# A decoder layer on eight cores: the scan's skip term is added by VectorE instead of by TensorE, and one routing stands ahead of the first expert evictions

## The chip, the cores and the metric

The kernel runs as one program on the 8 cores of a Trainium2 chip. Time is device microseconds of the slowest core. A core has TensorE (PE in the rows, its weight loads PEld), VectorE (DVE), ScalarE (ACT), GpSimd (POOL) and SyncE (SP), which here issues all transfers; each works through its own queue in order, and they wait for each other by semaphores. PSUM has eight banks of 512 fp32 columns.

## What is computed

One decoder layer over x of 4 batches, 1024 tokens and 256 channels: a selective scan ("mamba"), cross attention over 154 context rows, then a block with causal attention and a mixture of 8 experts. The change is in the scan's output and in the mixture's routing:

```python
a_mod = sigmoid(x_in @ A_proj_w + A_proj_b)            # x_in = silu(...), 512 channels, 16 states
def step(h, inp):
    a_t, b_t, c_t, x_t = inp
    h = a_t[:, :, None] * a_base * h + b_t[:, None, :] * x_t[:, :, None]
    y_t = einsum('bdn,bn->bd', h, c_t)
y = liquid_scan(x_in, a_mod, a_base, B_in, C_in)
y = (y + D * x_in) * silu(z)                           # D * x_in is the skip term
return residual + y @ out_proj_w
...
logits = h2 @ Wr + br
kmask = logits >= top_k(logits, 2)[0][..., -1:]
w = softmax(where(kmask, logits, -inf), axis=-1)       # the routing
mid = gelu(einsum('bsd,edf->bsef', h2, e_w1) + e_b1)   # exact gelu, 8 experts, 1024 wide
eo = einsum('bsef,efd->bsed', mid, e_w2) + e_b2
moe = einsum('bse,bsed->bsd', w, eo)
```

## The kernel before

Two cores share a batch. The even core (tiles named `early_`) takes the first 5 tiles of 128 tokens, the odd core (`late_`) the last 3; since the scan and the keys need everything before them, the odd core scans all 8 tiles, in four quarters of 256 tokens, and it is the slower of the two. `decoder_layer` writes both; everything below is the odd core's.

The order of all instructions is fixed when the kernel is built. `Plan` simulates four engine clocks with tables of costs (`PE_US`, `OUT_US`, `WORK_US`) and weaves several streams into one list of items (`plan.items`); each engine's program then walks that list. Where the planned TensorE would idle, `stay_busy` inserts filler products into a bank that is free (`busy`, L1763 and L1768); their number comes from the planned gap.

**The scan.** For a quarter q, `m_in`, `m_z`, `m_A` and `m_bc` project the tokens; `m_decay` on VectorE makes running products of decays in `F` and `zx` (double-buffered over quarters), in four stages: near, ends, over, far. After `m_decay` the tile `zx` holds x_in divided by the decays and `F` the decays up to each token; `m_fold` multiplies `F` by silu(z). Then the quarter's 512 channels go in two groups p = 0, 1 of 256 channels: `m_U` (L1440) projects to states, `m_scan` (L2220) scans over chunks on VectorE, `m_H` (L1870) copies the states on ScalarE, `m_J` (L1452) transposes them on TensorE, ScalarE copies that to `JT` (L1878), and `m_y` makes the output y of the group in one PSUM bank: for each of 2 blocks of 128 channels, products of `JT` with `CJ` (L1467, what comes from earlier chunks) and of `zT` with `Gm` (L1471, what comes from the same chunk), and a product of a diagonal matrix of D with `zx` (L1473, the skip term; `diag_D` is made by ScalarE once, L1813). VectorE's eviction `m_y` (L2233) multiplies `F` by that bank; the skip term may be added before since `zx` carries the inverse of the same decay. `m_out` (L1485) multiplies `F` by the output weights and waits for both evictions of the quarter; VectorE adds it to `X` (L2240).

In the queues the order of one quarter is: m_y of group 0, m_J of group 1, fillers, m_y of group 1, fillers, m_out. VectorE has between the two scans the stage "near" of the next quarter's decays, between the two evictions the stage "ends", and behind the second eviction the stages "over" and "far".

**The routing and the mixture.** Behind the last attention, `join_mixture` makes h2 and the logits (L1684, L1685). `route` (VectorE L2423 to L2437, with an Exp on ScalarE, L1947) makes the weights `WT`, `w_turn` (L1694) transposes them, VectorE copies them (L2446), `e_bias` (L1704) multiplies them by the second bias. Meanwhile the stream `mixture` runs the experts in 64 steps n: `up` (L1731, 6 products of 384 columns), Gelu by ScalarE (L1964), `mid` by VectorE (a cast L2463 and a difference L2465), and with a lag of 2 steps `down` (L1747, 6 products). ScalarE must load another function table whenever it turns from Gelu to Exp or back. The weights' pieces are cast by ScalarE (L1953) and GpSimd (L2585) as the steps go on.

## Time and profile before

| | us |
|---|---|
| median of 3 runs | 639.49 (638.71 to 641.66) |
| the profiled execution, whole | 639.77 |
| its span on its slowest core (core 3, odd) | 638.4 |
| spans of the odd cores 1, 3, 5, 7 | 637.1, 638.4, 634.5, 633.2 |
| spans of the even cores 0, 2, 4, 6 | 612.9, 614.6, 610.7, 606.5 |
| mean granted TensorE clock of core 3 | 0.930 |
| PE, DVE, ACT, POOL busy on core 3 | 571.7, 389.6, 247.3, 138.8 |

The profiled execution is 1.4 us longer than its span and 0.3 us over the median. In the rows a number at the start is microseconds from the span's start; "x16" behind a product of fp32 means 8 instructions, since each is two passes with a weight load each. A bracket "[4.99 <-PE late_PS L1473]" is the idle time of that engine just before, and who ended it. The granted clock is 1.00 at 2.4 GHz and 0.50 at 1.2 GHz.

### The profile page before, as it was taken

What the parts mean: (1) busy time and instruction counts of PE and PEld (TensorE: products, weight loads), DVE (VectorE), ACT (ScalarE), POOL (GpSimd) and SP (SyncE); (2) the same over time, 40 slices, a digit from 0 to 9 for tenths busy, and PEclk for the clock granted to TensorE, in tenths of its full rate; (3) what the DMA queues carried; (4) which work ended last, traced back from release to release, by engine and by line L of the source; (5) the groups of instructions that cost most, each with busy time, mean ns of one, the idle gap of its engine ahead of it and who ended that gap; (6) DMA issues with size and microseconds to landing.
All of it is one profiled execution on the core that took longest, in us unless ns stands there. A gap on an engine that the chain in (4) does not pass through costs nothing.

```text
span 638.4 us, 8496 instructions; the slowest of 8 cores (606.5 to 638.4 us)
## 1 busy us (share of the span) xinstructions
PE 571.7 (90%) x3260; PEld 393.0 (62%) x3260; DVE 389.6 (61%) x768; ACT 247.3 (39%) x470; POOL 138.8 (22%) x113
## 2 busy tenths in 40 slices
PE   4598899999969987789898989788899999999997
PEld 0477678787747743334434524333336899999996
DVE  1896653875785473876825497166515666666664
ACT  0342313222111065665440206735461555555531
POOL 0233203123041002311001000000000566566630
PEclk9697999999998995996989968979798999999999
DMA  2620100000024005212100620305000244544410
GB/s 67 204 63 7 29 29 2 1 1 1 1 60 97 1 26 166 60 32 74 51 0 1 168 55 0 69 1 135 0 3 0 80 145 144 145 144 142 132 29 25
DMA packets 32738, 38.15 MB, mean 60 GB/s; under 512 B 7649, under 2 KB 25644, under 8 KB 32684
## 3 DMA queue, kind: packets, MB, share of 16 engines
q1 hardware_dynamic: 32687, 37.51, 21.0%
q8 instruction: 28, 0.46, 0.3%
q14 instruction: 23, 0.19, 0.1%
HBM read 33.11 MB, written 4.38 MB: 59 GB/s over the span
## 4 chain that ended last, share of the span: by engine, by line
PE 53%; DVE 19%; ACT 4%; issue 2%; DMA 1%; POOL 1%; DVEq 0%
PE late_PS L1747 10%; PE late_PS L1731 10%; DVE late_mx L2291 6%; PE late_PS L1639 6%; PE late_PS L1617 3%; PE late_PS L1768 3%; PE late_PS L1586 3%; PE late_PS L1319 2%; PE late_PS L1650 2%; ACT late_pt L1924 2%; PE late_PS L1485 2%; PE late_PS L1602 2%; DVE late_oT L2320 1%; PE late_PS L1440 1%; DMA late_w_in<-in_L_ffn_e_w 1%
## 5 line engine op out<-in xcount | busy, mean ns | idle before, releaser
L2585 POOL TENSOR_TENSOR late_w<-late_w_in,late_w 128x512 fp32r<-128x512 f32 x64 | 82.2, 1287 | 95.6 <-ACT late_w L1953 95.6
L2291 DVE TENSOR_REDUCE late_mx<-late_PS 128x2 f32<-128x308 f32 (+3 forms) x112 | 75.6, 732 | 39.6 <-PE late_PS L1590 26.3
L1924 ACT ACTIVATE late_pt<-late_PS 128x384 f32<-128x384 f32 (+3 forms) x192 | 81.3, 520 | 45.7 <-PE late_PS L1617 31.6
L1731 PE MATMUL late_PS<-late_h,late_w 128*128 128x384 f32 x384 | 78.4, 340 | 0.0
L1747 PE MATMUL late_PS<-late_mid,late_w 128*128 128x384 f32 x384 | 77.1, 336 | 0.6 <-DVE late_mid L2465 0.5
L1731 PEld LDWEIGHTS late_PS<-late_h,late_w 128*128 128x128 f32 x384 | 68.8, 191 | 0.6 <-issue 0.6
L1747 PEld LDWEIGHTS late_PS<-late_mid,late_w 128*128 128x128 f32 x384 | 67.0, 188 | 1.7 <-DVE late_mid L2465 1.2
L2463 DVE CAST late_mid<-late_PS 128x384 fp32r<-128x384 f32 x64 | 35.6, 557 | 47.2 <-ACT late_PS L1964 47.1
L1964 ACT ACTIVATE late_PS<-late_PS,late_eb 128x384 f32<-128x384 f32 x64 | 35.5, 555 | 66.0 <-PE late_PS L1731 65.9
L1586 PE MATMUL late_PS<-late_keys,late_qs 96*128 96x154 bf16 (+1 forms) x224 | 47.9, 326 | 11.7 <-DVE late_mx L2291 7.2
L1617 PE MATMUL late_PS<-late_qs,late_keys 99*128 99x384 bf16 (+3 forms) x192 | 52.6, 362 | 6.3 <-ACT late_pt L1924 4.5
L2320 DVE RECIPROCAL late_oT<-late_PS 128x512 f32<-128x512 f32 (+1 forms) x6 | 18.5, 3090 | 47.7 <-PE late_PS L1650 47.7
L1617 PEld LDWEIGHTS late_PS<-late_qs,late_keys 99*128 99x128 bf16 (+1 forms) x192 | 18.8, 109 | 39.1 <-issue 13.8
L1953 ACT CAST late_w<-late_w_in 128x512 fp32r<-128x512 f32 x64 | 39.2, 613 | 8.4 <-DMA late_w_in<-in_L_ffn_e_w 8.0
L1912 ACT CAST late_qs<-late_PS 3x1024 bf16<-3x1024 f32 (+1 forms) x24 | 22.0, 933 | 48.0 <-PE late_PS L1602 47.6
L2514 POOL TENSOR_TENSOR late_sc<-late_sc,late_half 128x4 f32<-128x4 f32 (+1 forms) x3 | 3.8, 1260 | 163.7 <-DVE late_sc L2389 140.9
L1586 PEld LDWEIGHTS late_PS<-late_keys,late_qs 96*128 96x128 bf16 x224 | 16.7, 104 | 36.8 <-DVE late_mx L2291 18.5
L1768 PE MATMUL late_PS<-late_ident_bf 128*128 128x512 bf16 x161 | 38.0, 383 | 0.0
L2465 DVE TENSOR_TENSOR late_mid<-late_PS,late_mid 128x384 fp32r<-128x384 f32 x64 | 35.7, 557 | 2.2
L1763 PE MATMUL late_PS<-late_ident_bf 128*128 128x512 bf16 x126 | 30.9, 379 | 0.0
L2552 POOL TENSOR_TENSOR late_W<-late_K,late_w_mamba 128x512 f32<-128x512 f32 x16 | 19.4, 1232 | 46.6 <-DVE late_V L2220 46.6
L1768 PEld LDWEIGHTS late_PS<-late_ident_bf 128*128 128x128 bf16 x161 | 15.5, 98 | 21.3 <-issue 4.0
(257 smaller groups left out, 896.1 us busy)
## 6 DMA issues: line engine op xcount, KB each, us to landing
late_w_in<-in_L_ffn_e_w SPq DMA_DIRECT2D x64, 256.0 KB, 3.2
late_xq_store<-late_parts SPq DMA_DIRECT2D x4, 384.0 KB, 2.7
late_qs<-late_xq_store SPq DMA_DIRECT2D x8, 192.0 KB, 3.6
late_k_store<-late_parts SPq DMA_DIRECT2D x4, 384.0 KB, 2.5
late_keys<-late_k_store SPq DMA_DIRECT2D x8, 192.0 KB, 3.6
late_shares<-late_w_store SPq DMA_DIRECT2D x8, 192.0 KB, 3.6
late_w_mamba<-in_L_attn_in_proj_w SPq DMA_DIRECT2D x1, 1024.0 KB, 8.5
late_w_mamba<-in_L_attn_A_proj_w SPq DMA_DIRECT2D x1, 1024.0 KB, 6.8
```

Of the source, the lines that this page charges most:

```text
L1586: m = nc.tensor.matmul(banks(use)[:, base + c0:base + c1], queries(s, n, slice(0, ROWS))[:, j, t * P:(t + 1) * P], keys(s, n, j, c0, c1)[0 ...
L1617: m = nc.tensor.matmul(banks(use)[0:ksz, base + a:base + w], keys(s, n, j, k0, k0 + ksz)[0:STACKED], queries(s, n, slice(0, STACKED))[:, j ...
L1639: m = nc.tensor.matmul(gathered(s, n)[32 * j:32 * j + rows_of, a:w], (va_x, va)[s][0:ksz, i, n % G // 2, j, r:r + rows_of], pt[0:ksz, slot ...
L1731: m = nc.tensor.matmul(banks(use)[:, i * w:(i + 1) * w], w1[:, load % 2, k, a, f * P:(f + 1) * P], h2[:, k, bb, c0:c0 + w], start=(k == 0 ...
L1747: m = nc.tensor.matmul(banks(use)[:, k * stride:k * stride + w], w2[:, load % W2S, f, a, k * P:(k + 1) * P], mid[:, n % (LAG + 1), bb, i * ...
L1768: nc.tensor.matmul(PS[:, uses[key].bank, :], ident_bf[:], ident_bf[:, 0:1].to_broadcast([P, BANK]), start=True, stop=True)
L1924: nc.scalar.activation(pt[0:ksz, index % PTS, j0 % 2:j0 % 2 + per, a:w], banks(use)[0:ksz, 0:per * w].rearrange("p (j k) -> p j k", j=per) ...
L1953: nc.scalar.copy(piece_to(load, i, 0), piece_from(load, i)).then_inc(hi_made, 1)
L2291: nc.vector.tensor_reduce(mx[:, unit(s, n) % 2, t, j0:j0 + per], src, AX.X, ALU.max).then_inc(evicted["dve"], 1)
L2463: middle.step(nc.vector.tensor_copy(hi, gelu))
L2465: nc.vector.tensor_tensor(lo, gelu, hi.bitcast(F32), ALU.subtract).then_inc(evicted["dve"], 1)
L2585: nc.gpsimd.tensor_tensor(piece_to(load, i, 1), piece_from(load, i), piece_to(load, i, 0).bitcast(F32), ALU.subtract).then_inc(lo_made, 1)
```

## The change

`m_y` on TensorE loses the diagonal product, `diag_D` and its four ScalarE activations are gone, and with them the semaphore `diag_made`. VectorE's eviction becomes three instructions: for each of the group's two blocks, `zx` = `zx` times D plus the PSUM block, in place (`scalar_tensor_tensor`, D as a scalar for each partition), a wait for both, and `F` = `F` times `zx`. A wait in `decay_near` goes, since m_out of the same quarter comes later anyway. The planner's price of `m_y` becomes 3.25 on TensorE and 1.5 on VectorE. In `mixture`, the first item `mid` (n = 0) of a half that is the last one waits until as many routings are planned as there are halves; on the odd core there is one half, on the even core the condition never holds.

```diff
-         "m_U": 1.8, "m_J": 0.95, "m_y": 3.7, "m_out": 3.6, ...
+         "m_U": 1.8, "m_J": 0.95, "m_y": 3.25, "m_out": 3.6, ...
-          "m_U": 1.45, "m_J": 1.0, "m_y": 0.7, "m_out": 0.7, ...
+          "m_U": 1.45, "m_J": 1.0, "m_y": 1.5, "m_out": 0.7, ...
...
         done = self.work("dve", WORK_US["route"], "route", h)
+        self.done["routed"] += 1
...
                 done = self.clock.run("act", 0.1 + 0.6 * scale, self.uses["up", n].filled)
+                if n == 0 and half == len(share.halves) - 1:
+                    yield 0.0, self.after_done(("routed", half + 1))
                 self.add("mid", n)
...
-                        nc.tensor.matmul(banks(use)[:, at:at + P], zT[:, t, d0:d0 + P],
-                                         Gm[:, t, :], start=False, stop=False, skip_group_check=True)
-                    m = nc.tensor.matmul(banks(use)[:, k * TQ:(k + 1) * TQ], diag_D[:, p * KP + k, :],
-                                         zx[:, q % 2, p * KP + k, :], start=False, stop=True, skip_group_check=True)
+                        m = nc.tensor.matmul(banks(use)[:, at:at + P], zT[:, t, d0:d0 + P],
+                                             Gm[:, t, :], start=False, stop=True, skip_group_check=True)
...
-                    if name == "bc":
-                        for k in range(KI):
-                            m = nc.scalar.activation(diag_D[:, k, :], ident[:], ACT.Identity, scale=w_m["Dw"][:, k:k + 1])
-                        m.then_inc(diag_made, 1)
...
-                    wait_full("m_y", q - 2, KI // KP - 1)
...
-                nc.vector.tensor_tensor(F, F, banks(use)[:, 0:KP * TQ], ALU.mult).then_inc(evicted["dve"], 1)
+                for k in range(KP):
+                    y = zx[:, q % 2, p * KP + k, :]
+                    own.step(nc.vector.scalar_tensor_tensor(y, y, w_m["Dw"][:, p * KP + k:p * KP + k + 1],
+                                                            banks(use)[:, k * TQ:(k + 1) * TQ], ALU.mult, ALU.add))
+                own.settle()
+                nc.vector.tensor_tensor(F, F, flat(zx[:, q % 2, ks_, :]), ALU.mult).then_inc(evicted["dve"], 1)
```

**Place 1, TensorE, the end of m_y of group 1 and m_out in the first quarter, before** (`late_zx,late_diag_D` is the skip term, `late_ident_bf` the fillers, `late_w_mamba,late_F` m_out):

```order
L1467 MATMUL late_PS<-late_CJ,late_JT 128x64 x2
L1471 MATMUL late_PS<-late_Gm,late_zT 128x128
L1473 MATMUL late_PS<-late_zx,late_diag_D 128x256
L1763 MATMUL late_PS<-late_ident_bf 128x512 x4
L1485 MATMUL late_PS<-late_w_mamba,late_F 128x256 x8
```

and now:

```order
L1468 MATMUL late_PS<-late_CJ,late_JT 128x64 x2
L1472 MATMUL late_PS<-late_Gm,late_zT 128x128
L1762 MATMUL late_PS<-late_ident_bf 128x512 x8
L1484 MATMUL late_PS<-late_w_mamba,late_F 128x256 x8
```

The product is gone at each of the 16 places, and the planner puts 8 fillers for 4 ahead of m_out, here and in the second quarter; in the fourth it puts 1 where there was none. The rest of TensorE's order in the scan stands as it was.

**Place 2, VectorE, from the second scan of the first quarter on, before** (`late_V<-late_W` is the scan, `late_F<-late_F,late_PS` the eviction, behind it the decays of the next quarter):

```order
L2220 SCALAR_TENSOR_TENSOR late_V<-late_W,late_V 128x1056
L2224 COPY late_carry<-late_V 128x32
L2233 TENSOR_TENSOR late_F<-late_F,late_PS 128x512
L2142 TENSOR_TENSOR late_zx<-late_zx,late_decay 128x128
L2143 TENSOR_TENSOR late_F<-late_F,late_decay 128x128
```

and now:

```order
L2214 SCALAR_TENSOR_TENSOR late_V<-late_W,late_V 128x1056
L2218 COPY late_carry<-late_V 128x32
L2229 SCALAR_TENSOR_TENSOR late_zx<-late_zx,late_w_mamba,late_PS 128x256 x2
L2232 TENSOR_TENSOR late_F<-late_F,late_zx 128x512
L2136 TENSOR_TENSOR late_zx<-late_zx,late_decay 128x128
L2137 TENSOR_TENSOR late_F<-late_F,late_decay 128x128
```

Three instructions stand where one stood; nothing else moves.

**Place 3, TensorE at the routing, before** (`late_h,late_w` is up, `late_mid,late_w` down, `late_ident,late_WT` w_turn, `late_bcs_BG_CG 128x256` e_bias):

```order
L1731 MATMUL late_PS<-late_h,late_w 128x384 x18
L1747 MATMUL late_PS<-late_mid,late_w 128x384 x6
L1694 MATMUL late_PS<-late_ident,late_WT 8x128 x3
L1731 MATMUL late_PS<-late_h,late_w 128x384 x6
L1747 MATMUL late_PS<-late_mid,late_w 128x384 x6
L1704 MATMUL late_PS<-late_bcs_BG_CG 128x256 x3
```

and now:

```order
L1730 MATMUL late_PS<-late_h,late_w 128x384 x12
L1693 MATMUL late_PS<-late_ident,late_WT 8x128 x3
L1730 MATMUL late_PS<-late_h,late_w 128x384 x6
L1746 MATMUL late_PS<-late_mid,late_w 128x384 x6
L1703 MATMUL late_PS<-late_bcs_BG_CG 128x256 x3
```

Ahead of the transposed weights stand two steps of up instead of three steps of up and one of down; ahead of e_bias, three of up and one of down instead of four and two.

**Place 4, VectorE at the routing, before** (`late_lg` to `late_WT` is the routing, `late_mid` the experts' evictions):

```order
L2415 COPY late_lg<-late_PS 128x24
L2463 CAST late_mid<-late_PS 128x384
L2465 TENSOR_TENSOR late_mid<-late_PS,late_mid 128x384
L2423 MAX late_top<-late_lg 128x8 x3
...
L2437 TENSOR_TENSOR late_WT<-late_ex,late_sm 128x24
L2463 CAST late_mid<-late_PS 128x384
```

and now:

```order
L2414 COPY late_lg<-late_PS 128x24
L2422 MAX late_top<-late_lg 128x8 x3
...
L2436 TENSOR_TENSOR late_WT<-late_ex,late_sm 128x24
L2462 CAST late_mid<-late_PS 128x384
L2464 TENSOR_TENSOR late_mid<-late_PS,late_mid 128x384
```

The first mid stands behind the routing instead of ahead of it; two mids stand ahead of the copy of the turned weights (L2446) as before. On ScalarE the Exp moves one place, ahead of the first cast of a piece; on SyncE the store of the turned weights moves ahead of one of the pieces' transfers.

## Rows read from the trace of the kernel before

**Rows 1.** The page's chain that ended last, by engine.

```profile
PE 53%; DVE 19%; ACT 4%; issue 2%; DMA 1%; POOL 1%; DVEq 0%
```

**Rows 2.** Who ended VectorE's idle time before its eviction L2233: releaser, us, times.

```profile
  PE late_PS L1473: 24.1, 7
```

**Rows 3.** The chain, second quarter: start us, us, what.

```profile
128.41 0.43 PE late_PS L1473 x2
...
130.62 0.87 PE late_PS L1763 x4
```

**Rows 4.** Timeline, first quarter: start us, us, engine, line, instruction, idle before it.

```profile
89.34 0.69 DVE L2233 TENSOR_TENSOR late_F<-late_F,late_PS 128x512 f32<-128x512 f32 x1 [2.92 <-PE late_PS L1473]
...
90.17 3.71 PE L1485 MATMUL late_PS<-late_w_mamba,late_F 128*128 128x256 f32 x16
```

**Rows 5.** Timeline, second and third quarter.

```profile
124.61 1.09 PE L1452 MATMUL late_PS<-late_ident,late_J 128*128 128x128 f32 x8 [0.53 <-ACT late_J L1870]
...
167.92 1.09 PE L1452 MATMUL late_PS<-late_ident,late_J 128*128 128x128 f32 x8 [0.96 <-ACT late_J L1870]
...
173.76 1.88 PE L1319 MATMUL late_PS<-late_xT,late_Wq_x 128*128 128x512 f32 x4
...
175.48 3.63 PE L1485 MATMUL late_PS<-late_w_mamba,late_F 128*128 128x256 f32 x16
```

**Rows 6.** Timeline, fourth quarter.

```profile
214.35 0.85 PE L1586 MATMUL late_PS<-late_keys,late_qs 96*128 96x154 bf16 x10
214.55 0.69 DVE L2233 TENSOR_TENSOR late_F<-late_F,late_PS 128x512 f32<-128x512 f32 x1 [5.04 <-PE late_PS L1473]
...
215.29 3.73 PE L1485 MATMUL late_PS<-late_w_mamba,late_F 128*128 128x256 f32 x16
```

**Rows 7.** Timeline, VectorE instructions of the new ones' shapes.

```profile
201.50 0.41 DVE L2330 TENSOR_TENSOR late_bo_x<-late_bo_x,late_PS 128x256 f32<-128x256 f32 x1
201.82 0.41 DVE L2330 TENSOR_TENSOR late_bo_s<-late_bo_s,late_PS 128x256 f32<-128x256 f32 x1
...
237.79 0.69 DVE L1294 TENSOR_TENSOR late_full<-late_full,late_parts 128x512 f32<-128x512 f32 x1
```

**Rows 8.** Timeline at the start, VectorE beside GpSimd.

```profile
30.63 5.81 DVE L2021 TENSOR_TENSOR late_ucols<-late_cmask,late_pwU 128x64 f32<-128x64 f32 x2
```

**Rows 9.** Window of the second quarter: us, PE, PEld, DVE, ACT, POOL busy, clock, DMA, GB/s.

```profile
121.00:137.00 16.00, 15.45 (x96) 12.01 (x96) 11.46 (x27) 3.36 (x5) 0.00 (x0) 1.00 0.00 0
```

**Rows 10.** Timeline at the routing.

```profile
494.02 0.56 ACT L1964 ACTIVATE late_PS<-late_PS,late_eb 128x384 f32<-128x384 f32 x1 [2.80 <-PE late_PS L1731]
...
495.13 1.28 ACT L1947 ACT_TABLE_LOAD   x1
...
495.68 0.29 DVE L2423 MAX8 late_top<-late_lg 128x8 f32<-128x8 f32 x3
...
496.78 0.22 ACT L1947 ACTIVATE late_ex<-late_lg 128x24 f32<-128x24 f32 x1 [0.37 <-DVE late_lg L2428]
...
497.68 0.18 DVE L2437 TENSOR_TENSOR late_WT<-late_ex,late_sm 128x24 f32<-128x24 f32 x1
...
501.14 0.55 DVE L2446 COPY late_bcs_BG_CG<-late_PS 8x384 f32<-8x384 f32 x1
...
503.23 1.32 PE L1731 MATMUL late_PS<-late_h,late_w 128*128 128x384 f32 x6
```

**Rows 11.** The chain in the experts' stage: start us, us, what.

```profile
560.46 1.04 PE late_PS L1731 x6
```

**Rows 12.** Windows in the attention, columns as in rows 9.

```profile
317.00:320.00 3.00, 1.37 (x22) 1.00 (x24) 1.98 (x3) 0.78 (x4) 0.00 (x0) 1.00 0.38 131
320.00:324.00 4.00, 3.79 (x23) 1.21 (x14) 0.00 (x0) 3.98 (x7) 0.00 (x0) 1.00 0.00 0
368.00:371.00 3.00, 2.09 (x13) 0.83 (x12) 3.00 (x4) 0.00 (x0) 0.00 (x0) 1.00 0.90 222
372.00:375.00 3.00, 2.63 (x10) 0.82 (x9) 3.00 (x4) 0.00 (x0) 0.00 (x0) 0.50 0.00 0
```

More of the change, by code:

```diff
@@ L149 @@
 PE_US = {"o_bias": 0.9, "m_turn": 0.5, "m_in": 3.6, "m_z": 3.1, "m_bc": 1.45, "m_A": 5.9, "m_rep": 1.3, "m_G": 0.6, "m_zT": 1.0,
-         "m_U": 1.8, "m_J": 0.95, "m_y": 3.7, "m_out": 3.6, "x_turn": 1.0, "s_turn": 1.0, "r_turn": 0.5, "x_ctx": 0.35, "split": 1.65,
+         "m_U": 1.8, "m_J": 0.95, "m_y": 3.25, "m_out": 3.6, "x_turn": 1.0, "s_turn": 1.0, "r_turn": 0.5, "x_ctx": 0.35, "split": 1.65,
          "values": 0.9, "neg_rows": 0.55, "spread": 1.35, "o_proj": 1.0, "logits": 1.55, "w_turn": 0.45, "e_bias": 0.95, "up": 1.42, "down": 1.42,
@@ L154 @@
 OUT_US = {"o_bias": 0.4, "m_turn": 0.85, "m_in": 1.05, "m_z": 1.05, "m_bc": 0.36, "m_A": 1.6, "m_rep": 1.75, "m_G": 0.5, "m_zT": 1.0,
-          "m_U": 1.45, "m_J": 1.0, "m_y": 0.7, "m_out": 0.7, "x_turn": 1.25, "s_turn": 1.55, "r_turn": 0.85, "x_ctx": 0.43, "split": 0.7,
+          "m_U": 1.45, "m_J": 1.0, "m_y": 1.5, "m_out": 0.7, "x_turn": 1.25, "s_turn": 1.55, "r_turn": 0.85, "x_ctx": 0.43, "split": 0.7,
           "values": 0.45, "neg_rows": 1.0, "spread": 2.45, "merge": 1.2, "o_proj": 0.7, "logits": 0.12, "w_turn": 0.37, "e_bias": 0.64, "back": 0.64}
@@ L380, in __init__ @@
         self.rows_ready, self.pv_ready, self.stored, self.fetched = {}, {}, {}, {}
-        self.done = {of: 0 for of in ("first", "rows", "keys", "second", "raw", "end", "mixture", "early", "prepared")}
+        self.done = {of: 0 for of in ("first", "rows", "keys", "second", "raw", "end", "mixture", "early", "prepared", "routed")}
         self.h2_ready = {}
@@ L1460, in m_y @@
                 wait_free(pe, use)
-                pe.wait_ge(diag_made, 1)
                 for k in range(KP):
```

3 lines of the change are left out of this document (1 added, 2 removed).

## The prediction

> **What bounds the kernel now.** I read the spans of the cores first: the odd cores take 633 to 638 us, the even ones 607 to 615, so only what the odd cores do counts, and an even core would have to lose over 20 us to matter. The chain that ended last on core 3 runs through TensorE for 53% of the span and through VectorE for 19% [rows 1]. So a product that goes is worth its time only where TensorE itself is late at that place; where it waits for VectorE or ScalarE right behind, the time is swallowed. That must be read quarter by quarter in the scan, where the change is, and once more at the routing. In the attention between them nothing is changed, and in the expert stage nothing from the fifth step on.
>
> **What a diagonal product costs.** In the chain it takes 0.43 us (two passes) [rows 3]; two of them per m_y make 0.87 us, eight m_y make 6.9 us of TensorE. In the stretches at half clock more stands in the rows, but such a stretch ends at a time of its own, so what is taken out is worth its time at full clock. The four ScalarE activations and their semaphore go at 32 us; nobody waits for them in the trace, I cost them at nothing: ScalarE's next work there waits for TensorE. The wait taken out of the decays is already fulfilled by a later one: nothing.
>
> **What the new eviction costs.** No row shows it, so from its neighbours: two VectorE instructions of 128x256 with a PSUM source start 0.32 us apart and last 0.41; one of 128x512 with both sources in SBUF lasts 0.69 [rows 7]. That makes 0.32 + 0.41 + 0.04 (the wait between them) + 0.69 = 1.46 us, where one of 0.69 stood [rows 4]: +0.77 us, eight times. The lower bound is +0.41 (only one instruction of 128x256 more), the upper +1.1 (both at full length and longer waits). I take 0.77, since the rows have just these shapes.
>
> **Where the eviction is on the path.** VectorE was idle before 7 of the 8 evictions until TensorE's last diagonal product had ended, 24.1 us in all [rows 2]. So the eviction starts 0.87 us earlier each time, and the question is what waits behind it.
>
> *First quarter.* The m_J behind the first m_y starts with no wait, so 0.87 goes. The longer eviction there ends when the old one ended (0.87 less, 0.77 more), and the decays behind it keep their time. The second m_y gives another 0.87; m_out waits for its eviction (evicted from 89.34, m_out at 90.17 [rows 4]), so 0.77 comes back. Sum: -0.97. The fillers there become 8 for 4; four take 0.87 us [rows 3], eight 1.74, against 1.80 from the last product to m_out (0.20 to the eviction's start, 1.46, 0.14 to m_out), so they end just in time and cost nothing; with a shorter eviction they would set m_out's start, which is why a cheap eviction gains next to nothing more here.
>
> *Second quarter.* m_J had waited 0.53 us for ScalarE's copy of the states [rows 5], behind VectorE's scan: the first 0.87 only lengthens that wait. Second m_y: -0.87 + 0.77 = -0.10.
>
> *Third quarter.* m_J had waited 0.96 us [rows 5]: nothing again. Behind the second m_y stand the four products of the query split, 1.72 us from their start at 173.76 to m_out at 175.48 [rows 5], and the eviction starts 0.2 after the former and now takes 1.46: 1.66 plus a handover, just covered. So the 0.87 comes whole: -0.87. The first, longer eviction pushes the stage "ends" and the copy of xT behind it by 0.77; the split needs xT, which would be there 1 us before.
>
> *Fourth quarter.* m_J follows at once, 0.87; the second gives 0.87, and m_out waits for the eviction (end of the products 214.51, eviction from 214.55, m_out 215.29 [rows 6]), the key products between cover only what they covered before: +0.77. Sum: -0.97.
>
> The scan gives 0.97 + 0.10 + 0.87 + 0.97 = **2.9 us**, less than half of the 6.9 that is taken off TensorE. Behind it VectorE's and TensorE's work in the attention shifts as a whole.
>
> **GpSimd's share of the new instruction.** The third new instruction has both sources in SBUF, which the old one had not. How such a one can fare is shown at the start: two of 64 columns took 5.81 us [rows 8] while GpSimd made the weights' low parts. In the second quarter's window GpSimd is busy for 0.00 of 16 us [rows 9], and in the other quarters its last work before an eviction likewise ended over 4 us earlier, so I cost this at nothing. The Trainium skill (SBUF — State Buffer, section "SBUF: two separate sides") has VectorE and GpSimd take a shared pair of ports as an exclusive lock, also for a VectorE instruction with two SBUF inputs beside a GpSimd one that reads SBUF, the later one blocking whole. By that rule the change is exposed wherever the two meet; the trace agrees at the start, and the sum by it would be the same as long as they do not meet.
>
> **The routing.** Before, the first mid went ahead of the routing: Gelu at 494.02, mid, MAX at 495.68, Exp at 496.78, weights at 497.68 [rows 10]. Now VectorE has MAX and its followers done at once, and ScalarE turns to Exp right behind the first Gelu: 494.58, the table load of 1.28, Exp at 495.90, which is 0.88 earlier; so are the weights (done at 496.98) and w_turn (497.03). But TensorE has only two steps of up ahead of them, and idles from about 495.4 to 497.03, where it did a third step and the first down. Behind: w_turn 0.75, the third up and the first down 1.04 each [rows 11] (its mid now made from 497.0 to 498.2, in time), that is 499.86; e_bias must wait for the copy of the weights, which stands behind two mids, the second of which waits for the second Gelu (ScalarE: Exp, a cast of 0.61, the table load of 1.28, Gelu from 498.0): copy from 499.75 to 500.3, where it was 501.14 [rows 10]. e_bias 500.35 to 501.84, the fourth up and the second down to 503.92. Before, that state was reached at 503.23 [rows 10]: **+0.7 us**. From both sides: the idle times alone give +0.4; a stretch at half clock behind the new idle time would make it +2.0 (below). Behind it the experts' steps run without a gap, so it is not won back. The store of the turned weights and the pieces' transfers come some steps before they are needed: nothing.
>
> **The sum.** -2.9 + 0.7 = -2.2 us. The profiled execution of 639.77 (span 638.4) would be 637.6, and from the median of 639.49 it is **637.3 us**.
>
> **The rivals.**
>
> *The clock falls at the routing.* Speaks for it: TensorE idles 1.6 us in one piece, and the turned weights are small. In the attention a stretch with 2.09 of 3.00 us busy was followed by one at 0.50; but one with 1.37 of 3.00 was followed by full clock [rows 12], which speaks against it. If it falls, about 1.3 us of the work up to 501.8 is lost: 638.6. The Trainium skill (TensorE: Matmul & The Clock Gate, section "What's actually happening") has the clock throttled by default and released by activity; that speaks for this rival, at the same price.
>
> *A half-clock stretch goes, or the routing costs nothing.* Everything behind the scan comes 3 us earlier, and a stretch at 0.50 as from 372 to 375 [rows 12] may then find other work before it; each such one is worth up to 1.7 us. With it 635.6; without the routing's loss 636.6.
>
> *VectorE becomes the bound.* If the evictions were late everywhere (VectorE's chain scan, eviction, decays is long, and two of four m_J waited for it already), nothing of TensorE's 6.9 us would be left and eight times 0.77 would be added: 639.5 + 6.2 + 0.7 = 646.4, slower than before. It decides from where an eviction lasts over 1.46 + 2.2 / 3 = 2.2 us, since three of them stand bare ahead of an m_out; a single meeting with GpSimd would do that to one. Against it: the 24.1 us of idle time before the evictions.
>
> **How the numbers follow.** The forecast 0.56; the clock at the routing 0.14; a stretch gone or no loss 0.22; VectorE the bound, wholly or in part, 0.08. With the bounds of the eviction (+0.41 gains at most 0.3 in the fourth quarter, +1.1 loses 0.33 in three or four places) the forecast's own range is 636.3 to 638.7. The range over all is **635.2 to 640.3**. About 0.5%, 3.2 us, is what a measurement of this kernel can tell from no change: faster by more (under 636.3) takes most of the third case and the low edge of the first, 0.25; slower by more (over 642.7) most of the last, 0.05; the same 0.70.
>
> **What would show it.** The new eviction as 0.41, 0.41, 0.69 with 1.46 from first start to end; m_J still waiting in the second and third quarter, by some 1.4 and 1.8 us; m_out 1.0, 1.1, 1.9 and 2.9 us earlier than before, quarter by quarter, relative to the start of the scan; MAX before the first mid, a TensorE gap of 1.6 us ahead of w_turn, and e_bias about 1.4 us earlier but the fifth up 0.7 later in relation to the first. Wrong it would be if m_out of the second or third quarter moved by more than its terms, if an eviction took over 2 us, or if the attention between 219 and 491 changed its own length by more than 1 us.

## The result and the profile after

The changed kernel takes 643.53 us (median of 20 runs), the kernel before 639.82 beside it: ratio 1.0052, 95% interval 1.0035 to 1.0068. The forecast was 637.3 with a range of 635.2 to 640.3. The change makes the kernel slower by about 3.5 us where a gain of 2.2 was forecast. A second comparison gave 1.0047 (1.0024 to 1.0069). Ratios, intervals and means over executions leave out those in which all cores of a die ran at a lower clock and some per cent longer (1 of 20 here), a slow state that the kernel before has as well. The profiled execution took 642.88 us, its span is 641.5 on core 3.

The chain that ended last in the kernel after, by engine:

```profile
PE 54%; DVE 19%; ACT 3%; issue 2%; DMA 1%; POOL 1%; SPq 1%; DVEq 0%
```

It is the chain of [rows 1] over again, so the kernel has no new bound as a whole. What differs stands in three places. The first is the eviction. Timeline of the third quarter, core 3 after (start us, us, engine, line, instruction, idle before it), VectorE:

```profile
167.11 0.87 DVE L2229 SCALAR_TENSOR_TENSOR late_zx<-late_zx,late_w_mamba,late_PS 128x256 f32<-128x256 f32 x2
168.01 0.69 DVE L2232 TENSOR_TENSOR late_F<-late_F,late_zx 128x512 f32<-128x512 f32 x1
168.62 0.39 DVE L2136 TENSOR_TENSOR late_zx<-late_zx,late_decay 128x128 f32<-128x128 f32 x1
```

The eviction lasts from 167.11 to 168.70 (168.01 + 0.69), 1.59 us, where 1.46 was forecast. VectorE still waits for TensorE ahead of most of them (who waited for whom, us in total, times, the longest; core 3 after; [rows 2] before):

```profile
DVE late_zx L2229 <- PE late_PS L1472: 17.3, 6, 5.0
```

So VectorE did not become the bound of the scan. The second place is TensorE in the same quarter:

```profile
164.70 1.04 PE L1493 MATMUL late_PS<-late_ident,late_tokens 128*128 128x128 f32 x8
167.93 1.09 PE L1454 MATMUL late_PS<-late_ident,late_J 128*128 128x128 f32 x8 [2.18 <-ACT late_J L1865]
168.85 2.14 PE L1762 MATMUL late_PS<-late_ident_bf 128*128 128x512 bf16 x5
...
174.27 1.88 PE L1321 MATMUL late_PS<-late_xT,late_Wq_x 128*128 128x512 f32 x4
176.12 1.13 PE L1484 MATMUL late_PS<-late_w_mamba,late_F 128*128 128x256 f32 x4
```

and the windows of that stretch (PE, PEld, DVE, ACT, POOL busy, granted clock, DMA, GB/s):

```profile
167.00:170.00 3.00, 2.08 (x12) 1.39 (x13) 2.81 (x9) 1.82 (x2) 0.00 (x0) 0.84 0.00 0
170.00:173.00 3.00, 3.00 (x17) 2.64 (x15) 1.98 (x5) 0.07 (x1) 0.00 (x0) 0.59 0.00 0
```

The wait ahead of m_J is 2.18 us instead of 0.96 [rows 5], as forecast and a little more. Behind it the five fillers take 2.14 us instead of 1.25, since the clock has fallen to half (1.2 GHz): m_out starts 8.19 us behind m_J, where it was 7.56 before. The kernel before had full clock here on all four odd cores; the changed one has it on the other three (6.83 us), and on core 7 the second quarter shows the same fall (8.31 us for 6.92).

The third place is the routing. Timeline, core 3 after:

```profile
492.87 3.86 PE L1730 MATMUL late_PS<-late_h,late_w 128*128 128x384 f32 x12
...
496.71 0.22 ACT L1942 ACTIVATE late_ex<-late_lg 128x24 f32<-128x24 f32 x1
...
497.51 1.26 POOL L2584 TENSOR_TENSOR late_w<-late_w_in,late_w 128x512 fp32r<-128x512 f32 x1 [11.46 <-ACT late_w L1948]
497.60 1.21 DVE L2436 TENSOR_TENSOR late_WT<-late_ex,late_sm 128x24 f32<-128x24 f32 x1
...
498.87 0.82 PE L1693 MATMUL late_PS<-late_ident,late_WT 128*8 128x128 f32 x6 [2.15 <-DVE late_WT L2436]
...
507.12 1.20 PE L1730 MATMUL late_PS<-late_h,late_w 128*128 128x384 f32 x6
```

and its windows:

```profile
495.00:498.00 3.00, 1.72 (x6) 1.21 (x4) 0.94 (x4) 2.95 (x5) 0.49 (x1) 0.71 0.00 0
498.00:500.00 2.00, 1.13 (x8) 0.84 (x9) 1.97 (x4) 1.82 (x3) 0.86 (x2) 1.00 0.54 135
500.00:504.00 4.00, 4.00 (x15) 3.50 (x14) 2.56 (x5) 1.09 (x2) 2.46 (x2) 0.57 0.23 69
```

Three things are to be seen. Exp comes early, as the change wants. The last product of the routing, 0.18 us long before [rows 10], takes 1.21 and ends 0.04 us behind GpSimd's product, which began 0.09 ahead of it. And TensorE, idle for 2.15 us ahead of w_turn, falls back to half clock soon after it has resumed. The fifth up stands 14.25 us behind the first (507.12 less 492.87). Before, the first up stood at

```profile
491.70 4.84 PE L1731 MATMUL late_PS<-late_h,late_w 128*128 128x384 f32 x18
```

and the fifth at 503.23 [rows 10], 11.53 behind. The difference is 2.7 us, where 0.7 was forecast. The attention changed on this core as well: from the last m_out to the first up core 3 takes 278.8 us, where it took 276.4; the other three odd cores take 276.2 to 276.3.

**The scan in quarters.** Taken from the starts of m_J and m_out in the timelines of the four odd cores (us, cores without a half-clock stretch in the interval; they agree within 0.03):

| from the quarter's first m_J to m_out | before | after | difference | forecast |
|---|---|---|---|---|
| first | 8.59 + 6.82 | 7.72 + 6.87 | -0.82 | -0.97 |
| second | 6.47 + 6.88 | 6.47 + 6.92 | +0.04 | -0.10 |
| third | 7.78 + 7.56 | 8.14 + 6.83 | -0.37 | -0.87 |
| fourth | 5.78 + 6.73 | 4.92 + 6.77 | -0.82 | -0.97 |

The first number of a pair runs to the second m_J, the second from there to m_out. The first quarter's pair of after is from cores of later runs with the same scan, as all four cores of this execution had a stretch there. The sum is -2.0 us where -2.9 was forecast.

### The profile page after: what moved, and what is told of

Read it like the earlier page. It is cut to its first block, busy times and chain, and to the rows that moved or that the text cites. A ratio compares the mean times of both kernels' runs of the same rounds, so it can differ in the third digit from the quotient of the medians.

```text
span 641.5 us, 8461 instructions; the slowest of 8 cores (607.6 to 641.5 us)
## 1 busy us (share of the span) xinstructions
PE 571.4 (89%) x3237; PEld 392.3 (61%) x3237; DVE 397.0 (62%) x784; ACT 246.7 (38%) x466; POOL 139.0 (22%) x113
## 4 chain that ended last, share of the span: by engine, by line
PE 54%; DVE 19%; ACT 3%; issue 2%; DMA 1%; POOL 1%; SPq 1%; DVEq 0%
PE late_PS L1746 11%; PE late_PS L1730 11%; DVE late_mx L2290 6%; PE late_PS L1638 5%; PE late_PS L1767 3%; PE late_PS L1616 3%; PE late_PS L1585 3%; PE late_PS L1321 2%; PE late_PS L1649 2%; PE late_PS L1484 2%; PE late_PS L1601 2%; PE late_PS L1762 1%; DVE late_oT L2319 1%; ACT late_pt L1919 1%; PE late_PS L1468 1%
## 5 line engine op out<-in xcount | busy, mean ns | idle before, releaser
L1767 PE MATMUL late_PS<-late_ident_bf 128*128 128x512 bf16 x161 | 38.1, 383 | 0.0
L1762 PE MATMUL late_PS<-late_ident_bf 128*128 128x512 bf16 x135 | 33.9, 387 | 0.0
L1638 PE MATMUL late_PS<-late_pt,late_va_or_context 128*17 128x384 f32 (+5 forms) x256 | 27.0, 491 | 2.8 <-ACT late_pt L1919 2.8
```

The lines of the kernel that those rows point to most:

```text
L1638: m = nc.tensor.matmul(gathered(s, n)[32 * j:32 * j + rows_of, a:w], (va_x, va)[s][0:ksz, i, n % G // 2, j, r:r + rows_of], pt[0:ksz, slot ...
L1762: nc.tensor.matmul(PS[:, 7, :], ident_bf[:], ident_bf[:, 0:1].to_broadcast([P, BANK]), start=True, stop=True)
L1767: nc.tensor.matmul(PS[:, uses[key].bank, :], ident_bf[:], ident_bf[:, 0:1].to_broadcast([P, BANK]), start=True, stop=True)
```

## The experiments

The theory, A in what follows: the scan gives about 2 us; the routing takes 2.7 and not 0.7, through GpSimd's hold and the clock; and the wider wait ahead of m_J lets the clock fall. The rivals: the skip term itself does harm (on VectorE, or in the attention), or the routing costs what was forecast.

**1. The parts apart.** The kernel before against itself (control), and each part alone (skip_only, route_only):

> The kernel before, unchanged, beside itself: ratio 1.000 within its interval. It is here for the odd cores' spans and granted clocks over many executions, of which only one was at hand. If the changed kernel lost by its own order of work, the control's odd cores lose 41 to 43 us to half clock on average, against 44.5 in the changed kernel; if that was only which stretches an execution happens to meet, the control loses 44 to 45 as well.

> The skip term on VectorE alone, the routing as before. Theory A (the scan gives about 2 us, the routing takes it back and more): 637.5 to 638.5, ratio 0.996 to 0.998, the way from the first step of up to the end 146.5 us on each odd core as before. Theory B (the skip term itself does harm, through the evictions or through what half-clock stretches it shifts into the attention): 640 to 642.5, ratio 1.001 to 1.005, with the loss between the last m_out and the first up.

On the changed kernel:

```diff
-        self.done["routed"] += 1
...
-                if n == 0 and half == len(share.halves) - 1:
-                    yield 0.0, self.after_done(("routed", half + 1))
```

> The routing ahead of the first mid alone, the skip term on TensorE as before. Theory A: 642.5 to 643.5, ratio 1.004 to 1.006: the fifth step of up 2.6 us later in relation to the first, one more stretch at half clock from 7 to 11 us behind the first up on each odd core, and VectorE's last product of the routing 1.2 us long where it was 0.18. Theory B: the routing costs what was forecast, 0.7 us, ratio 1.000 to 1.002.

On the kernel before:

```diff
+        self.done["routed"] += 1
...
+                if n == 0 and half == len(share.halves) - 1:
+                    yield 0.0, self.after_done(("routed", half + 1))
```

Measured: control 1.0006 (0.998 to 1.0032); skip term alone 0.9995 (0.9966 to 1.0025); routing alone 1.004 (1.0013 to 1.0068). The routing costs what theory A said, about 2.6 us in the ratio (the interval allows 0.8 to 4.4), and VectorE's last product takes 1.21 us. One part of that expectation missed: half clock behind the gap came on three of the four odd cores and not on core 5, though its gap is as long:

```profile
496.42 0.82 PE L1697 MATMUL late_PS<-late_ident,late_WT 128*8 128x128 f32 x6 [2.15 <-DVE late_WT L2440]
```

```profile
498.00:501.00 3.00, 2.91 (x15) 2.19 (x13) 2.15 (x4) 1.09 (x2) 2.02 (x2) 1.00 0.09 19
```

The skip term alone does not give the 2 us: its ratio was forecast at 0.996 to 0.998 by theory A and at 1.001 to 1.005 by theory B, and it lies between. Its trace shows a part of the reason: the way from the second m_J to m_out in the third quarter is 6.83 us on two odd cores and 8.15 on the other two. That is 0.7 us for an average core; the interval of 1.9 us to either side does not tell whether more is missing. On this chip all kernels, the control too, also had long stretches of the experts' stage at a third level, as these windows of the control's core 1 show:

```profile
510.00:514.00 4.00, 4.00 (x25) 4.00 (x24) 2.07 (x5) 2.19 (x4) 2.43 (x3) 1.00 0.50 164
516.00:524.00 8.00, 8.00 (x43) 8.00 (x42) 5.74 (x11) 3.27 (x6) 4.85 (x4) 0.81 0.54 158
```

That makes the comparison of losses useless: the control's odd cores lose 47.0 us to a lower clock on average, where the expectation had 41 to 45. So the control was repeated (below).

**2. The routing's last product.** One source in SBUF instead of two (unlocked):

> The changed kernel, but the weights' last product (exponentials times reciprocal sums, 128x24) as three instructions with a scalar per row, so that VectorE reads one source in SBUF instead of two. If it was held 1.0 us by GpSimd's product that begins 0.1 us ahead of it, the three take under 0.3 us in all, w_turn comes 0.9 us earlier (5.1 us behind the first up instead of 6.0) and the ratio falls by 0.001 to 0.0015 against the changed kernel's 1.0052; if the half-clock stretch is due to a gap of this length, it goes too, and another 0.002. If it was not GpSimd, the three together still take 1.2 us or end when GpSimd's product ends, and nothing changes.

```diff
-                nc.vector.tensor_tensor(WT[:, share.at[h]:share.at[h] + tiles], weight,
-                                        sm[:, 1, 0:tiles].unsqueeze(2).to_broadcast([P, tiles, E]),
-                                        ALU.mult).then_inc(wt_made, 1)
+                for t in range(tiles):
+                    m = nc.vector.tensor_scalar(WT[:, share.at[h] + t], ex[:, t], sm[:, 1, t:t + 1], None, ALU.mult)
+                m.then_inc(wt_made, 1)
```

Measured: 1.0025 (0.9999 to 1.0051), and no release. Timeline of its core 5, VectorE, then GpSimd:

```profile
499.31 1.47 DVE L2437 TENSOR_SCALAR late_WT<-late_ex,late_sm 128x8 f32<-128x8 f32 x3
```

```profile
499.21 1.26 POOL L2584 TENSOR_TENSOR late_w<-late_w_in,late_w 128x512 fp32r<-128x512 f32 x1 [11.56 <-ACT late_w L1948]
```

The three instructions end 0.3 us behind GpSimd's product and not ahead of it; the first takes 1.20 us, the other two 0.22 each. So TENSOR_SCALAR, with a single source in SBUF, is held as well. The Trainium skill (VectorE: DVE Perf Modes, section "What auto-detection actually checks") has the engine take its two-port mode 2x_2P when a single source and the result are in SBUF and their sizes fit; by that rule it can be held like an instruction with two sources, and the trace agrees. It is not so for every instruction with one source: the three MAX8 of the kernel before [rows 10] lie wholly beside a product of GpSimd and take 0.15 to 0.16 us each, as without one. Here the hold was then avoided in time (piece_later):

> The changed kernel, but ScalarE casts the piece of the next expert's weights behind the second Gelu instead of ahead of it, so GpSimd's product of it begins 1.9 us later. If VectorE's last product of the routing was held by GpSimd's, it takes 0.18 us again, w_turn starts 5.0 to 5.3 us behind the first up instead of 6.0, and e_bias 9.2 to 9.5 behind it. Whether the half-clock stretch behind stays is open: theory C (the length of TensorE's gap decides) has it gone on most odd cores, ratio 1.000 to 1.002; theory D (the low share of work from the first up on decides, as it fell there even on cores that were early) has it on most, 1.003 to 1.004.

```diff
-                for i in range(at * PIECES // len(of_load), (at + 1) * PIECES // len(of_load)):
-                    self.piece(load + 1, i)
+                first_piece = at * PIECES // len(of_load)
+                if n == 1 and half == len(share.halves) - 1:
+                    first_piece = 0
+                if not (n == 0 and half == len(share.halves) - 1):
+                    for i in range(first_piece, (at + 1) * PIECES // len(of_load)):
+                        self.piece(load + 1, i)
```

Measured: 1.0008 (0.9987 to 1.003), as theory C had it. Its core 1, VectorE:

```profile
494.00 0.18 DVE L2440 TENSOR_TENSOR late_WT<-late_ex,late_sm 128x24 f32<-128x24 f32 x1
```

The product takes 0.18 us again, w_turn stands 4.6 to 5.3 us behind the first up (5.6 to 6.4 in the changed kernel) and e_bias 8.4 to 9.1, earlier than expected. That GpSimd's product was what held VectorE is shown by this. The gap ahead of w_turn is 1.1 to 1.5 us, and on three of four odd cores all is at full clock behind it; on the fourth, core 5, the half clock of the first steps lasts until 7.7 us behind the first up.

**3. The clock at the routing.** The hold left in, the gap filled (filled8):

> The changed kernel with 8 filler products, 1.7 us at full clock, in TensorE's gap ahead of w_turn. If the half-clock stretch behind the gap costs what the changed kernel loses there beyond the order of its work (1.3 of 2.6 us), it is gone on all odd cores, e_bias starts 9.3 to 9.6 us behind the first up instead of 10.4 to 10.9, and the ratio is 0.002 lower than the changed kernel's, at 1.002 to 1.003. If not, w_turn and e_bias stay at 6.0 and 10.4 or later.

```diff
         idle = start - self.pe_end
+        if key[0] == "w_turn" and key[1] == self.share.halves[-1]:
+            self.items.insert(-1, ("busy", 8, key))
-        if self.spare and idle >= IDLE:
+        elif self.spare and idle >= IDLE:
```

Measured: 1.0019 (1.0001 to 1.0037). Windows of its core 3, where w_turn starts at 499.80:

```profile
500.00:504.00 4.00, 3.92 (x22) 3.01 (x20) 3.46 (x7) 1.86 (x4) 2.20 (x2) 1.00 0.16 54
```

The clock stays at full (2.4 GHz) on all four odd cores, and e_bias stands 9.25 to 9.47 us behind the first up, as expected; the ratio lies at the lower edge of what was expected. The runs together split the routing's cost. Start of the fifth Gelu behind the first up, us, cores 1, 3, 5, 7:

| kernel | | mean |
|---|---|---|
| before | 12.87, 12.89, 12.87, 12.45 | 12.77 |
| changed | 15.45, 15.49, 15.61, 15.89 | 15.61 |
| changed, gap filled (filled8) | 14.38, 14.19, 14.34, 14.26 | 14.29 |
| changed, piece later | 13.49, 13.33, 14.03, 13.72 | 13.64 |
| changed, piece later and fillers (best_after) | 13.34, 13.06, 13.31, 13.26 | 13.24 |

From the last row to the first, the new order itself costs 0.5 us; GpSimd's hold 1.0 (14.29 less 13.24); the clock 1.3 (15.61 less 14.29). Together 2.8. The clock's part is borne out by two cores with the hold and the unfilled gap on which the clock did not fall behind it: core 5 of route_only has its fifth Gelu at 14.08, core 1 of unlocked at 14.25. Over the four executions with that gap unfilled (changed twice, route_only, unlocked) it was at half clock on 14 of 16 odd cores, with the gap filled on none of four.

**4. The wait ahead of m_J.** Fillers in the second and third quarter's wait, the routing as before (gap_filled), and all three remedies in the changed kernel (best_after):

> The skip term on VectorE and the routing as before, and 4 and 8 filler products more ahead of the second m_J of the second and the third quarter, where TensorE waits 1.4 and 2.2 us for ScalarE's copy. Theory A (these waits, which grew by 0.87 us, let the clock fall in some executions): the way from the second m_J to m_out is 6.92 us in the second and 6.83 in the third quarter on all four odd cores, where 2 of 4 took 8.15 without the fillers; ratio 0.997 to 0.999. Theory B (the fall has nothing to do with the waits): 1 or 2 of 4 odd cores take 8.15 again, ratio as without them, 0.9995.

```diff
         idle = start - self.pe_end
+        if key[0] == "m_J" and key[2] == 1 and key[1] in (1, 2):
+            self.items.insert(-1, ("busy", (0, 4, 8)[key[1]], key))
+            return
```

> The three together: fillers ahead of the two m_J, the piece behind the second Gelu, and 4 fillers ahead of w_turn. If the causes are the right ones, the scan gives its 2 to 2.9 us on every odd core and the routing costs nothing: 636.5 to 638.5 where the kernel before takes 639.5, ratio 0.996 to 0.998. If something else takes the scan's gain, the ratio stays at 1.000 or above.

Best_after is the changed kernel with this edit, that of piece_later, and that of filled8 with 4 in place of 8. Measured: gap_filled 0.9966 (0.9948 to 0.9984), a little below its expectation, best_after 0.9981 (0.9955 to 1.0006), just above what was expected of it. TensorE in the third quarter of gap_filled, core 3, and a window behind it:

```profile
164.80 1.04 PE L1493 MATMUL late_PS<-late_ident,late_tokens 128*128 128x128 f32 x8
165.68 1.90 PE L1767 MATMUL late_PS<-late_ident_bf 128*128 128x512 bf16 x8
168.03 1.09 PE L1454 MATMUL late_PS<-late_ident,late_J 128*128 128x128 f32 x8 [0.45 <-ACT late_J L1865]
168.96 1.25 PE L1762 MATMUL late_PS<-late_ident_bf 128*128 128x512 bf16 x5
...
174.86 0.48 PE L1484 MATMUL late_PS<-late_w_mamba,late_F 128*128 128x256 f32 x1
```

```profile
170.00:173.00 3.00, 2.98 (x25) 2.78 (x25) 2.05 (x6) 0.17 (x1) 0.00 (x0) 1.00 0.00 0
```

m_J still waits for ScalarE and starts when it did in the changed kernel (8.14 us behind the quarter's first m_J); only the clock is kept, and m_out stands 6.83 us behind it. So the wait was no loss in itself; what followed it was.

**5. Without the skip term.** To tell the wider wait from the longer eviction, a kernel that leaves the skip term out and so computes another output (left_out):

> The skip term is left out altogether: no diagonal product, and VectorE's eviction is the single product of 128x512 as before; 4 filler products ahead of m_out in the first two quarters, as before; the routing as before. It prices the eviction and repeats the wider wait ahead of m_J. Theory A: from the second m_J to m_out 5.95 us in the first and second quarter and 5.9 in the fourth, 0.9 less than with the three instructions; 6.7 in the third, where the query split covers it, or 8.1 on about half of the odd cores, since the wait ahead of m_J is 2.2 us as with VectorE's skip term and has no fillers. Theory B (the longer eviction on VectorE is what makes the clock fall): 6.7 on all four.

On skip_only, with 4 fillers for 8 ahead of the first two m_out:

```diff
-                for k in range(KP):
-                    y = zx[:, q % 2, p * KP + k, :]
-                    own.step(nc.vector.scalar_tensor_tensor(y, y, w_m["Dw"][:, p * KP + k:p * KP + k + 1],
-                                                            banks(use)[:, k * TQ:(k + 1) * TQ], ALU.mult, ALU.add))
-                own.settle()
-                nc.vector.tensor_tensor(F, F, flat(zx[:, q % 2, ks_, :]), ALU.mult).then_inc(evicted["dve"], 1)
+                nc.vector.tensor_tensor(F, F, banks(use)[:, 0:KP * TQ], ALU.mult).then_inc(evicted["dve"], 1)
```

Measured: 0.9932 (0.9907 to 0.9956). From the second m_J to m_out 5.95, 6.01 and 5.86 us in the first, second and fourth quarter, 0.91 less than with three instructions each time (6.87, 6.92, 6.77), and 6.70 in the third: the eviction's price is 0.91, not 0.77. The longer way appears without the longer eviction: 8.06 on core 5 in the third quarter, 7.41 for 6.01 on core 3 in the second. Theory B of this run, that the longer eviction makes the clock fall, does not hold.

All traces together, odd cores on which the second or the third quarter took its longer way (by 1.3 to 1.4 us):

| wait ahead of m_J | kernels | cores |
|---|---|---|
| as before, 0.53 and 0.96 us | before, control twice, route_only | 0 of 16 |
| wider, 1.4 and 2.2 us (1.8 in unlocked and left_out) | changed twice, skip_only twice, unlocked, piece_later, filled8, left_out | 16 of 32 |
| wider and filled | gap_filled twice, best_after, q1_four, q1_four_shifted | 0 of 20 |

The longer way came 4 times in the second quarter and 12 times in the third. Filled with products the wait is not followed by it; whether it is the length of the wait or how little TensorE does around it that matters, these runs do not tell apart.

**6. Two smaller differences, and the changed kernel again.**

> The changed kernel again, as company for the three others on the same chip. By what was seen so far: ratio 1.003 to 1.007; of its four odd cores about half show the longer way (8.1 to 8.3 us instead of 6.83) from the second m_J to m_out in the second or third quarter; the fifth Gelu stands 15.4 to 15.9 us behind the first up, where it was 12.9 before.

> The kernel with the filled waits (skip term on VectorE, old routing), and 4 fillers instead of 8 ahead of the first quarter's m_out. Where a half-clock stretch lies over them, 8 fillers took m_out 0.4 to 0.9 us back (7.3 to 7.75 us from m_J on seven of ten cores); with 4 it is 6.87 on all four, also on the cores with the stretch. Ratio 0.995 to 0.997, 0.5 to 1 us under the kernel with 8.

On gap_filled:

```diff
+        if key == ("m_out", 0):
+            self.items.insert(-1, ("busy", 4, key if not self.spare else None))
+            return
```

> The same, and in the even cores' part of the program alone, which stands ahead of the odd cores' part, the weights' product is written as instructions per row block, so that the odd cores' VectorE instructions stay the same but stand three places further back. In the kernels with the skip term on VectorE the odd cores' first m_J to second in the third quarter is 8.14 us and in the one that had those three more instructions 7.78, as before the change. If the place of the code makes the difference, it is 7.78 here and the ratio is 0.0005 lower; if the difference came from the odd cores' own instructions, 8.14.

On q1_four:

```diff
+                if len(share.halves) == 2:
+                    for t in range(tiles):
+                        m = nc.vector.tensor_scalar(WT[:, share.at[h] + t], ex[:, t], sm[:, 1, t:t + 1], None, ALU.mult)
+                    m.then_inc(wt_made, 1)
+                    return
```

Measured: the changed kernel 1.0047, with the longer way on two of four cores and the fifth Gelu at 15.45 to 16.09; q1_four 0.9984 (0.9967 to 1.0002), q1_four_shifted 0.9979 (0.9962 to 0.9997). The expectation of q1_four missed, in its ratio and in its way: the fillers of the first quarter were not at fault, with 4 of them m_out still takes 7.74 us from m_J on three of four cores. With the shorter m_y a half-clock stretch that begins ahead of m_J reaches past it; the quarter as a whole keeps most of its gain (from its first m_J to m_out 17.0 us on average over 16 odd cores with the product, 16.3 over 48 without it, stretches and all, against 15.41 and 14.59 without stretches). The other expectation held: the third quarter's first interval is 7.78 or 7.79 us on all four cores with the three instructions more ahead of the odd cores' code, and 8.14 without them; unlocked, which has such instructions in both parts, has 7.78 too. VectorE, third quarter, first without them (skip_only, core 1), then with them (q1_four_shifted, core 3):

```profile
152.71 0.21 DVE L2192 TENSOR_TENSOR late_V<-late_carry,late_kappa 128x32 f32<-128x32 f32 x1
154.66 1.29 DVE L2198 TENSOR_TENSOR late_V<-late_PS,late_K 128x512 f32<-128x512 f32 x2 [1.74 <-PE late_PS L1439]
```

```profile
147.10 0.21 DVE L2198 TENSOR_TENSOR late_V<-late_carry,late_kappa 128x32 f32<-128x32 f32 x1
148.69 1.29 DVE L2204 TENSOR_TENSOR late_V<-late_PS,late_K 128x512 f32<-128x512 f32 x2 [1.38 <-PE late_PS L1445]
```

**7. The skip term once more, on one chip.**

> The skip term on VectorE alone, the routing as before, beside the next two on one chip. Theory A (the fall of the clock at the wider wait takes most of the scan's gain): ratio 0.998 to 1.000, and the longer way from m_J to m_out in the second or third quarter on about half of the odd cores. Theory E (there is a further loss, in the attention, whenever the scan ends at another time): ratio 1.000 or above, and from the last m_out to the first up over 278 us on one or two of the four odd cores.

> The same with 4 and 8 fillers in the two waits. Theory A: ratio 0.996 to 0.998, 0.0015 to 0.002 below the one without fillers on the same chip, no longer way in the second and third quarter, and the attention at 276.0 to 276.6 us on three or four odd cores. Theory E: the attention over 278 on one or two odd cores here as well.

> The kernel before beside itself: 1.000, from the last m_out to the first up 275.4 to 276.4 us on all four odd cores. It gives the mean loss to half clock of its odd cores over many executions on this chip, for the two above: if the skip term with filled waits loses no more than this one, the fillers have given back all that the clock took.

Measured: 0.9999 (0.9974 to 1.0023), 1.0005 (0.998 to 1.0029), 1.0001 (0.9977 to 1.0026). The longer way appeared on one of four cores of the first, on none of the second. The second's ratio missed its expectation and is not below the first's, so the fillers' gain is not shown in the whole time here; it is shown in the traces' intervals. Over the four comparisons of a kernel with the skip term on VectorE, the old routing and filled waits (0.9966, 0.9984, 0.9979, 1.0005) the plain mean is 0.9984, about 1 us faster than before. They are the fastest complete kernels here, by an amount near what can be measured. Theory E, a further loss in the attention, stays open. The control missed its expectation: its attention (from the last m_out to the first up) took 278.7 and 278.9 us on two odd cores, so such lengths need no change of the kernel. But in all traces of complete kernels together they are more frequent behind the wider wait:

| wait ahead of m_J | attention, mean us | over 278 us on |
|---|---|---|
| as before | 276.5 | 2 of 16 odd cores |
| wider | 277.4 | 10 of 28 |
| wider and filled | 276.6 | 3 of 20 |

Which stretches of the attention run at half clock varies from execution to execution in every kernel, and these counts are too small to tell a cause from chance.

## Why the prediction was wrong

**The removed products, right; the new eviction, a size off.** 0.87 us went where TensorE was the bound (8.59 to 7.72, 5.78 to 4.92), and nothing in the quarters whose m_J waits for ScalarE, as forecast. The eviction costs 0.91 more, not 0.77: the two PSUM instructions take 0.87 together where 0.73 was reckoned from [rows 7].

**The third quarter, off by 0.5.** The whole -0.87 was forecast since the query split just covered the eviction. It doesn't quite: 7.56 to 6.83 is -0.73. The rest, +0.36 in the first interval, is the start of one VectorE instruction that changes when instructions are added in the other cores' part of the program; the rows of before had no sign of it. The 6.70 us of left_out are 7.56 less 0.87, the query split's bound as the forecast had it, so in the changed kernel it is the eviction that ends last here, by 0.13.

**The first step that failed: a wait that only gets longer costs nothing.** For the second quarter the text said that the 0.87 "only lengthens that wait", for the third "nothing again": the removed 0.87 us only lengthens TensorE's wait. The wait itself is harmless, but behind the longer one the clock fell on half of the odd cores (16 of 32), 1.3 to 1.4 us each time, and on none of 20 where it was filled. The rival on the clock was set up for the routing alone, though the same question belonged to every wait that the change widens.

**The second step that failed: the routing at +0.7.** The order itself costs 0.5, near the forecast's 0.7. GpSimd's port was costed at nothing, and only the eviction's places in the scan were examined, where indeed nothing met. At the routing the moved instructions meet the product of a weights' piece, which costs 1.0. The Trainium skill (SBUF — State Buffer, section "SBUF: two separate sides"), named in the forecast, has the later one of such a pair blocked for the whole of the other; the trace agrees to 0.04 us. The trace of before had such a hold at this very place (core 3, GpSimd, then VectorE):

```profile
495.19 1.30 POOL L2585 TENSOR_TENSOR late_w<-late_w_in,late_w 128x512 fp32r<-128x512 f32 x1 [10.41 <-ACT late_w L1953]
```

```profile
496.01 0.52 DVE L2426 TENSOR_TENSOR late_keep<-late_lg,late_top 128x24 f32<-128x24 f32 x1
```

This instruction of 128x24 ends 0.04 us behind GpSimd's and takes 0.52 us, on each odd core of before 0.50 to 0.52; in the changed kernel, where GpSimd is idle at that time, it takes 0.18. The forecast moved the routing without asking what held it there and what would hold it at its new time. And the clock's fall was given 0.14 of the chance, at 1.3 us. The price was right, the chance was not: behind the gap all eight odd cores of the two profiles of the changed kernel were at half clock, and three of four in route_only and in unlocked. The window with 1.37 of 3.00 us busy and full clock [rows 12] was taken as evidence against it. One such window says little: with the hold the gap became 2.15 us long instead of 1.6, and without the hold (1.1 to 1.5 us) no new fall behind the gap was seen.

**The account.** For an average odd core: scan -2.0, longer way +0.7 (half of the cores, 1.35 us), routing +2.8, together +1.5. The first two are borne out by the traces: from the first m_J to the last m_out, half-clock stretches and all, the odd cores take 141.8 us with the skip term on TensorE (mean of 16), 140.6 with it on VectorE (28), 139.8 with filled waits (20). Measured over the executions of the second comparison, the mean span of the odd cores rises from 636.2 to 638.9 us, by 2.8; the time lost to a lower clock (span times one less the mean granted clock) rises from 42.1 to 45.9, and what is left falls by 1.0. With filled waits and the old routing the lost time stays at 42 to 43 and the rest falls by 1.7 to 2.4: that is the scan's 2.0. Some 1.3 us of the changed kernel's loss is not placed. Some of it may lie in the attention (277.2 us on average over the eight profiled odd cores of the changed kernel, 276.5 with the old m_y), which the forecast let shift "as a whole". It had named a change of more than 1 us there as a sign of being wrong, and the slowest core of the profile shows one of 2.4 us. The cause is open. The time measured lies where the forecast had put 0.05 of the chance, nearly all of it for VectorE as the bound. That the slowest of four cores sets the time adds to the loss, since the cores' lost times spread wider (standard deviation 4.5 us for 3.1 before).

**VectorE as the bound**, the rival on the slower side, was not what happened: six of eight evictions still wait for TensorE, and the price per eviction is far from the 2.2 us at which it would have decided.

## What to carry to other kernels

A product that goes from TensorE ahead of a wait makes the wait longer; before calling that free, look what the clock does behind waits of the new length, and fill them. When small instructions move in time, list what the engine that shares their port does at the new time, also for those that the change only shifts. And where a fall of the clock depends on chance, count it over the cores of several executions before giving a chance for it. An instruction that takes longer in the trace of before than others of its shape shows such a meeting already.

## What had not been expected of the hardware

- VectorE's TENSOR_SCALAR of 128x8, with one source in SBUF, was held by GpSimd's product like an instruction with two (1.47 us for three); MAX8 beside such a product was not (0.29 us for three).
- Three more VectorE instructions in the other cores' part of the program moved a start in the odd cores' third quarter by 0.36 us (idle 1.74 against 1.38), on every core each time. What does it is open.
- One of at least four chips granted 0.81 in stretches of the experts' stage, in the kernel before too. The Trainium skill (TensorE: Matmul & The Clock Gate, section "Seeing it yourself") describes a limiter that takes a whole die to 13/16 once three of its cores run dense products, and holds it while the load lasts. The level agrees. The rest does not: the other chips did not show it under the same load, it came in stretches, and in the control cores 0 and 1 had stretches of 9.9, 9.9, 12.3 and 7.9 us where cores 2 and 3 of the same die had 6.7, 7.9, 10.3 and 14.8.
- Waits of 2.2 us ahead of m_J were followed by half clock on some cores and not on others of the same execution. The page TensorE: Matmul & The Clock Gate of the Trainium skill, section "What's actually happening", has what watches TensorE's activity run freely, not started anew with a kernel; that would fit, and no run here tests it.
